# Layer norms of a two-layer vision tower: the normalisation on ScalarE instead of VectorE

**Trace summary.** How to read it: one execution, slowest core, us unless ns; L and a number is a source line. 1 busy time by engine, 2 the same in 40 slices (tenths; PEclk the granted TensorE clock), 3 DMA queues, 4 the chain that set the end, 5 groups by cost and what they waited for, 6 DMA issues and landing times. The chain is left out here.

```text
span 1442.6 us, 18438 instructions
## 1 busy us (share of the span) xinstructions
PE 944.9 (65%) x6198; PEld 688.7 (48%) x6199; DVE 774.1 (54%) x1822; ACT 357.0 (25%) x690; POOL 341.7 (24%) x414
## 2 busy tenths in 40 slices
PE   6792764576776476776576776476300499999980
PEld 5571553455655354655354555365200265655550
DVE  4785567764657764757764757764240132323324
ACT  1110232422224422224422224421000122222210
POOL 1442310023220022320023320022047222222220
PEclk9786896787776877876877876875555699999995
DMA  7423600000000000000000000000196311111115
GB/s 239 124 79 92 150 9 1 0 1 9 17 11 1 0 1 11 18 9 1 0 1 11 10 1 1 0 1 9 45 345 206 114 52 53 51 51 55 50 41 202
DMA packets 67262, 74.74 MB, mean 52 GB/s; under 512 B 9895, under 2 KB 59744, under 8 KB 67184
## 3 DMA queue, kind: packets, MB, share of 16 engines
q1 hardware_dynamic: 51867, 54.35, 12.7%
q0 software_dynamic: 5568, 11.73, 2.4%
q10 hardware_dynamic: 9754, 7.68, 1.7%
HBM read 47.51 MB, written 26.22 MB: 51 GB/s over the span
## 5 line engine op out<-in xcount | busy, mean ns | idle before, releaser
L954 POOL TENSOR_TENSOR t_sc<-t_sc,t_mx 101x592 f32<-101x592 f32 x64 | 76.6, 1196 | 297.0 <-DVE t_mx L768 297.0
L1087 PE MATMUL ps<-t_xt,attn_w 128*128 128x296 f32 x384 | 132.5, 487 | 6.0 <-ACT t_xt L991 6.0
L1163 PE MATMUL ps<-t_v,t_pt 111*64 111x51 f32 (+3 forms) x1536 | 91.1, 234 | 26.5 <-ACT t_pt L1020 26.2
L1163 PEld LDWEIGHTS ps<-t_v,t_pt 111*64 111x64 f32 (+1 forms) x1536 | 85.8, 146 | 45.8 <-issue 45.8
L1140 PE MATMUL ps<-t_region,t_qt 64*37 64x148 f32 (+1 forms) x1024 | 63.4, 374 | 64.7 <-DVE t_v L753 37.4
L1544 PE MATMUL ps<-ew,mxt 128*128 x208 | 105.4, 630 | 0.0
L935 POOL TENSOR_TENSOR t_rstd<-t_var,half 99x3 f32<-99x3 f32 x32 | 28.2, 880 | 324.9 <-DVE t_var L713 324.5
L1562 PE MATMUL ps<-ew,mht 128*128 x416 | 103.0, 390 | 0.0
L1597 DVE COPY mht<-ps 128x512 f32<-128x512 f32 x52 | 35.7, 687 | 123.9 <-PE ps L1553 123.9
L1087 PEld LDWEIGHTS ps<-t_xt,attn_w 128*128 128x128 f32 x384 | 80.7, 226 | 30.8 <-issue 9.9
L1512 POOL DMA_INDIRECT weighted_d<-mo,result_row x52 | 50.5, 971 | 172.2 <-issue 166.8
(11 more groups left out here) (208 smaller groups left out, 1882.2 us busy)
## 6 DMA issues: line engine op xcount, KB each, us to landing
ew<-in_W SPq DMA_DIRECT2D x32, 512.0 KB, 6.0
x<-in_x SPq DMA_DIRECT2D x8, 864.0 KB, 5.3
xs_d<-filler SPq DMA_DIRECT2D x2, 3354.0 KB, 26.4
mx<-xs_d SPq DMA_DIRECT2D x52, 129.0 KB, 2.0
t_h_in<-tokens_d SPq DMA_DIRECT2D x8, 297.0 KB
base_d<-t_qf SPq DMA_DIRECT2D x8, 297.0 KB
xn<-base_d SPq DMA_DIRECT2D x1, 2376.0 KB
ew<-weighted_d ACTq DMA_DIRECT2D x8, 297.0 KB
```

Source lines behind the costliest of these rows:

```text
L954: g.tensor_tensor(s3, s3, c.mx2[0:PR, q % 2, :].unsqueeze(2).broadcast_to([PR, H, T]), ALU.subtract)\
L1087: mm = t.matmul(c.ps[:, bank, 0:NT], w[:, which, i, P * f:P * f + P], c.xt[:, i, 0:NT], start=(i == 0), stop=(i == 1))
L1163: mm = t.matmul(c.ps[64 * i:64 * i + m, 3, Y0 + DV * h:Y0 + DV * (h + n)], c.pt[:, g, 64 * i:64 * i + m], c.v[:, 2 * (q % NPAIR) + i, h:h ...
```

**Starting point.**

- time, median of 3: 1446.6 us (1446.15 to 1450.65)
- span of the profiled execution: 1442.6 us
- tower's iterations: about 298 to 1040 us, the first begins earlier
- TensorE matmul busy: 944.9 us (65%)
- VectorE busy: 774.1 us (54%)
- ScalarE busy: 357.0 us (25%)
- GpSimd busy: 341.7 us (24%)

**Computes.**

```python
def _layernorm(x, axis=-1, eps=1e-05):
    m = jnp.mean(x, axis=axis, keepdims=True)
    v = jnp.var(x, axis=axis, keepdims=True)
    return (x - m) / jnp.sqrt(v + eps)
...
    h = _L0_tok_ref(x, ...)                        # 64 images, 37 tokens each, 256 features
    h = h + _L0_attn_ref(_layernorm(h), ...)       # rotary, causal, 16 heads
    h = h + _L0_ffn_ref(_layernorm(h), ...)        # ternary weights, 8-bit activations, conv, SiLU
    h = h + _L1_attn_ref(_layernorm(h), ...)       # relative bias, 16 heads
    h = h + _L1_ffn_ref(_layernorm(h), ...)        # 16 experts, the best 2 of each token
```

**Patch.** The three passes of each normalisation (subtract the mean, multiply by rstd) leave VectorE. VectorE computes the tile shift = -mean * rstd in one small operation, and ScalarE computes xh = rstd * h + shift with three Identity activations. The points at which the steps are merged follow; two of them move: quantise_input from 0.056 to 0.075, and the evacuation before the router from 2.2 to 2.4.

```diff
--- before.py
+++ after.py
@@ -537,7 +537,7 @@
     SIGNALS = dict(
         h_loaded=16, base_stored=16,
         ln=16,
-        ln_power=4, xt_mm=3, xt=3,
+        ln_power=4, ln_shift=4, xt_mm=3, xt=3,
         qk_mm=8, q0=4, rope_mm=4, rope_cos=4, rope_sin=4, rope_sum=4, q1=4, keys=4,
         v_mm=4, v_ev=4, vt_mm=8, values=8,
         score_mm=8, biased=8, row_max=8, shifted=8, prob=8, probt_mm=8, probt=8, pv_mm=8, inv_sum=8, y=8,
@@ -559,7 +559,7 @@
         c.h_in = sb(f"h_in{s}", [R, J, D])
         c.base = c.qf
         c.st, c.mv = sb(f"st{s}", [R, J, 6]), sb(f"mv{s}", [R, J, 2])
-        c.var, c.rstd = sb(f"var{s}", [R, J]), sb(f"rstd{s}", [R, J])
+        c.var, c.rstd, c.shift = sb(f"var{s}", [R, J]), sb(f"rstd{s}", [R, J]), sb(f"shift{s}", [R, J])
         c.xt = sb(f"xt{s}", [P, 2, NTP])
         c.qt = sb(f"qt{s}", [P, 2, NT])
         c.v = sb(f"v{s}", [GK, NI, H, DV])
@@ -713,13 +713,10 @@
             v.tensor_scalar(c.var[:, :], c.mv[:, :, 1:2].rearrange("p j o -> p (j o)"), EPS, None, ALU.add)\
                 .then_inc(c.sem["ln"], 1)
 
-        def normalise(c, it, n):
+        def mean_shift(c, it, n):
             wait(v, c, it, "ln_power", n + 1)
-            h = c.h_in if n == 0 else c.h
-            for j in range(J):
-                xj = v.tensor_scalar(c.xh[:, j, :], h[:, j, :], c.mv[:, j, 0:1], c.rstd[:, j:j + 1],
-                                     ALU.subtract, ALU.mult)
-            xj.then_inc(c.sem["ln"], 1)
+            v.scalar_tensor_tensor(c.shift[:, :], c.mv[:, :, 0:1].rearrange("p j o -> p (j o)"), -1.0, c.rstd[:, :],
+                                   ALU.mult, ALU.mult).then_inc(c.sem["ln_shift"], 1)
 
         def rotate(c, it):
 
@@ -876,8 +873,8 @@
                 yield 0.001
                 layer_norm(c, it, 1)
                 yield 0.05
-                normalise(c, it, 1)
-                yield 0.056
+                mean_shift(c, it, 1)
+                yield 0.075
                 quantise_input(c, it)
                 for m in range(MH + 1):
                     yield 0.18 + 0.035 * m
@@ -901,7 +898,7 @@
                 yield 0.0
                 layer_norm(c, it, 2 * l)
                 yield 0.084
-                normalise(c, it, 2 * l)
+                mean_shift(c, it, 2 * l)
                 if l == 0:
                     yield from rotate(c, it)
                 yield from spread_keys(c, it, l)
@@ -919,7 +916,7 @@
             if l == 1:
                 layer_norm(c, it, 3)
                 yield (NPAIR + 2.316) / PAIR_SPAN
-                normalise(c, it, 3)
+                mean_shift(c, it, 3)
                 yield 0.975
                 wait(v, c, it, "logit_mm", 1)
                 v.tensor_tensor(k.logits[:, bass.ds(it * (CTX * J) + c.s * J, J), :],
@@ -986,6 +983,14 @@
 
 
     def scalar_program(a):
+        def normalise(c, it, n):
+            wait(a, c, it, "ln_shift", n + 1)
+            h = c.h_in if n == 0 else c.h
+            for j in range(J):
+                xj = a.activation(c.xh[:, j, :], h[:, j, :], ACT.Identity, bias=c.shift[:, j:j + 1],
+                                  scale=c.rstd[:, j:j + 1])
+            xj.then_inc(c.sem["ln"], 1)
+
         def evacuate_x(c, it, n):
             wait(a, c, it, "xt_mm", max(n, 1))
             a.activation(c.xt[:, :, :], c.ps[:, 0:2, 0:NTP], ACT.Copy).then_inc(c.sem["xt"], 1)
@@ -1028,6 +1033,8 @@
             a.activation(dst, src[:, :, :, 0:T], ACT.Copy).then_inc(c.sem["yt"], 1)
 
         def ffn(c, it):
+            yield 0.055
+            normalise(c, it, 1)
             yield 0.13
             wait(a, c, it, "xq_mm", 1)
             src = bft(c.ps[:, 0, :])[:, 0:2 * J * (R + 1)].rearrange("p (f j t) -> p f j t", f=2, j=J)
@@ -1051,6 +1058,8 @@
                 return
             l = int(name[-1])
             if name.startswith("project"):
+                yield 0.095
+                normalise(c, it, 2 * l)
                 yield 0.15
                 evacuate_x(c, it, 2 * l)
                 yield from queries_keys(c, it, l)
@@ -1067,7 +1076,9 @@
                     yield (0.407, 1.308, p + 1.9)[min(p + 2, 2)] / PAIR_SPAN
                     exponent(c, it, q + 2)
             if l == 1:
-                yield (NPAIR + 2.2) / PAIR_SPAN
+                yield (NPAIR + 2.32) / PAIR_SPAN
+                normalise(c, it, 3)
+                yield (NPAIR + 2.4) / PAIR_SPAN
                 evacuate_x(c, it, 3)
 
         run(a, stage)
```

**Estimate beforehand.** No engine was taken as full: chains hopping between engines and one group queueing behind the other set the time. +1.2 us per iteration, over four iterations and the uncovered ends about +5 us, gave 1451.5 us, range 1440 to 1463.

**After the run.** Slower: a run takes 2.0% more time than it did.

The change made the kernel slower: 1476.57 us (median of 4 runs) against 1448.34 us (4 runs), ratio 1.0203, 95% interval 1.0171 to 1.0235. That is about 28 us, and above the range of the prediction. The profiled execution had a span of 1472.5 us.

The account below looks back on a forecast made before the run.

Parts of the forecast that it names:

- the wait of the normalisation itself in ScalarE's queue: ScalarE's passes standing behind the other group's work: the prediction had no term for it and gave it no time.
- the in-order queue: On ScalarE, a normalisation waiting for its bias holds the other group's exponentials and evacuations; no separate size given.
- The plain chain: Bias, hop and three ScalarE passes: 1.6 to 2.1 us, making the tile 0.5 to 1.0 us later where TensorE waits.
- VectorE's relief: VectorE free about 0.85 us sooner; the other group gains 0.8 us or more, at three of eight normalisations per iteration.
- The sum of the rest: Per iteration, four normalisations lengthen by 0.9 us, three give back 0.8 us, one neutral: +1.2 us; about +5 us overall.
- GpSimd's stretching: GpSimd would no longer stretch the normalisation passes once off VectorE; one had run 1.91 us for three.

**Why the prediction was wrong.**

The prediction said 1451.5 us, within 1440 to 1463 us, and 1476.6 us was measured. The forecast was about 5 us slower, and the kernel became 28 us slower: the direction was right and the size was not.

**The main cause.** ScalarE took its instructions in the order of its program, and the normalisations had been put behind the other context's work there. The worst place is the feed-forward of context b: its passes waited 2.37, 4.07 and 2.37 us in the three iterations of the loop after their bias was ready, behind four evacuations of queries and keys that each waited for matmuls. (1.7 of the 4.07 us were not the order's: the granted clock had fallen to 0.50, and those matmuls took 5.94 instead of 4.25 us.) Moving this one normalisation behind the first of the four took the kernel from 1.0203 to 1.0116 of the time before. Moving also the first stage's normalisation ahead of the other context's exponential, where it had stood 1.83 us, took it to 1.0054. So 1.5% of the 2.0% is where the passes stood in ScalarE's order, not that ScalarE did them. The reverse holds too: the kernel before with only the four normalisations of b's feed-forward on ScalarE, in the change's place, took 1.0076 times as long, 11 us for 4 of 32.

**The step that failed: the wait of the normalisation itself in ScalarE's queue, priced at nothing.** The prediction named the in-order queue, but only in the other direction: a normalisation that waits for its bias holds up the other context's exponentials and evacuations. It had no term for a normalisation that waits behind them. On VectorE the passes had begun 0.04 us after the power in b's feed-forward and 0.45 to 0.6 us after it in the first stage. Moving the two places gave 22 us back; with that for this term beside its +5 us, the forecast would have been about 1473 us.

**The plain chain: right in size.** This is the way from GpSimd's power over the bias to the last normalised tile where nothing is ahead of it in a queue. 0.5 to 1.0 us longer was forecast where TensorE waits for the tile; 0.72 us was measured (1.81 against 1.09 us). Three passes were put at 1.3 to 1.8 us and took 1.58 us: one takes 585 ns, and they follow each other every 0.50 us, not every 0.35 us as the SiLU passes did. The Trainium skill, in "ScalarE: Activation LUTs", section "What ACT_TABLE_LOAD costs", gives 186 ns + 0.833 ns for each column, 93 ns more for each per-partition operand, and an overlap of 93 ns back to back. By that page one pass of 256 columns with both operands is an estimated 585 ns, and the trace agrees: 583 to 601 ns.

**VectorE's relief: right in kind.** The prediction had the other context gain 0.8 us or more where VectorE is free sooner. The other context's reciprocal came 1.75 us sooner against the operations around it, and its score bias 0.9 us.

**The sum of the rest: near by luck.** It came to +5 us, four times +1.2 us, and the kernel with the two places moved was 7.8 us slower than before (1.0054). The terms do not bear it out. From the second to the fourth iteration that kernel lost nothing: its offset from the trace of before was 4.7, 5.0 and 4.3 us at the same normalisation in the second, third and fourth iteration. Of the 9.8 us between the two traces 1.5 us stood before the first normalisation was reached, 3.3 us came in the first iteration, 2.2 us in the last one, and 3.4 us behind the last power, where the chain itself makes 0.72 us. What made the rest is not shown.

**GpSimd's stretching: wrong.** "GpSimd no longer stretches the passes" holds for the passes and not for the chain. The bias operation, on 3 columns, took 0.16 us alone and 1.75 us at 705.95 us, ending with GpSimd's 1.80 us addition that began 0.06 us earlier. The chain lost there, with 1.6 us, about what the three VectorE passes had lost (2.54 instead of 1.06 us). The Trainium skill, in "SBUF — State Buffer", section "Who interferes with whom", says that a VectorE instruction with two SBUF inputs contends with a GpSimd instruction that reads SBUF, and that ScalarE waits for nobody; the trace agrees with both: the stretched bias operation ended with GpSimd's, and the ScalarE passes kept to 583 to 601 ns, also the 26 of them that ran beside a GpSimd operation.

**Why a wait cost more than its length.** In the loop the three waits in b's feed-forward added 15.9 us to the distance between the changed kernel and the one with both places moved, and their own excess was 8.7 us (2.33, 4.03 and 2.33 us). TensorE's granted clock is a candidate for the rest. The changed kernel, in its idle stretch and the one behind it (columns: stretch, length, then busy us and instructions of TensorE matmul, its weight load, VectorE, ScalarE and GpSimd; the clock is behind GpSimd's):

```profile
711.40:716.60 5.20, 0.00 (x0) 0.00 (x0) 2.97 (x9) 1.94 (x4) 0.00 (x0) 0.97 0.00 0
716.60:722.00 5.40, 5.35 (x23) 4.06 (x24) 1.78 (x5) 2.12 (x4) 0.00 (x0) 0.50 0.00 0
```

The kernel before:

```profile
695.50:699.00 3.50, 0.00 (x0) 0.00 (x0) 3.22 (x10) 0.50 (x1) 0.00 (x0) 1.00 0.00 0
699.00:704.00 5.00, 4.88 (x25) 3.55 (x26) 1.80 (x6) 2.79 (x5) 0.00 (x0) 0.67 0.01 2
```

With both places moved:

```profile
699.90:703.20 3.30, 2.22 (x8) 1.29 (x7) 2.81 (x9) 1.62 (x4) 0.00 (x0) 0.93 0.00 0
703.20:709.00 5.80, 4.85 (x33) 3.49 (x34) 2.92 (x9) 4.32 (x7) 0.00 (x0) 1.00 0.00 0
```

After 5.3 us of idling the granted clock was 0.50, the 1.2 GHz level throughout; before, after 3.6 us, 0.67 on average; with the idling cut to 1.3 us it was 1.00, the 2.4 GHz level. It was so in all three iterations: the second group of matmuls behind the wait (L1098, four of 296 columns) took 2.18 us each time in the changed kernel and 1.16 us with both places moved. With only this normalisation on ScalarE the clock behind 5.3 us of idling was 0.63, so idling does not set it alone.

The clock does not carry much of the difference all the same. Summed over the three stretches from the power of b's feed-forward to that of the next normalisation (columns: total length, then busy us), first the changed kernel, then the one with both places moved:

```profile
sum 159.96, PE 88.80 PEld 68.08 DVE 118.74 ACT 61.65 POOL 18.52; mean PE 29.60 PEld 22.69 DVE 39.58 ACT 20.55 POOL 6.17
...
sum 144.04, PE 86.07 PEld 65.97 DVE 118.78 ACT 61.85 POOL 18.53; mean PE 28.69 PEld 21.99 DVE 39.59 ACT 20.62 POOL 6.18
```

Of the 15.9 us TensorE's busy time is 2.7 us; the other 13.2 us are idling of TensorE. Over the whole execution its matmuls were busy 954.8 us in the changed kernel and 955.7 us with both places moved, against 944.9 us before. So the clock does not separate these two kernels, but both have some 10 us more of busy matmuls than the kernel before, and that may be a part of what stays lost with the places moved. No run held the clock apart from the waits: this is argued, not shown.

**What stays of the plain chain.** Sharing the tiles between ScalarE (one) and VectorE (two), with the places moved, took the chain from 1.81 to 0.84 us and the kernel from 1.0054 to 0.9989. That is 9 to 10 us for 25.5 us less between power and tile. A microsecond of the chain counted for less than 0.4 there, net of the two passes that went back to VectorE; that the other context covers the rest is likely and not shown. A microsecond of waiting in the queue counted for more than one: moving the two places took 15.2 us out of the way from power to tile and 21.6 us out of the kernel. One more ScalarE pass of 0.50 us in every normalisation of the changed kernel took it from 1.0203 to 1.0339, about 20 us for 20.9 us more between power and tile, of which some 5 us were longer waits in that same queue. The two merge points that the change also moved cost nothing on the kernel before (1.0004, interval 0.9991 to 1.0017).

**What to carry to other kernels.**

When work moves to a less busy engine, list what will stand directly ahead of it in that engine's program, and ask when each of those is released; 25% busy says nothing about it. In a kernel of interleaved chains the place in the order can cost more than the longer operation: here 1.5% of the time, against 0.5% that stayed with the two places moved. The merge points are a part of the change and need to be set anew for the engine that receives the work. A share between both engines undid the whole loss (0.9989, interval 0.9978 to 1.0000), and was no clear gain over VectorE alone.

**What was not expected of the hardware.**

- A VectorE operation on 99x3 elements took 1.75 us instead of 0.16 us beside a GpSimd addition of 1.80 us. It was stretched at nine of its 32 places, at six of them to 0.74 us beside a GpSimd operation of 1.18 us that had begun 0.46 us earlier: each time it ended within 0.02 us of GpSimd's.
- ScalarE passes with bias and scale from columns followed each other every 0.50 us for 256 columns, where SiLU passes of 296 columns without a column operand came every 0.35 us.
- After 5.3 us without a matmul TensorE's next 5.4 us ran at a granted clock of 0.50, and after 1.3 us the next 5.8 us at 1.00; the same four matmuls took 2.18 and 1.16 us. With only b's feed-forward on ScalarE it was 0.63 after 5.3 us.
- The clock also fell ahead of a wait: the same sixteen matmuls took 5.94 us at a mean granted clock of 0.71 in one iteration of the changed kernel and 4.25 us at 1.00 in the two others, and the queue behind them waited 4.07 instead of 2.37 us.
